# A 512-column bf16 product ahead of TensorE's waits in two layers, and full-width scores in one of them

**Profile.** The page is one execution under the profiler, slowest core; times in us unless marked ns, Lnnn a source line. Parts: engine busy times, 40 slices in busy tenths (PEclk is TensorE's granted clock), DMA queues, the critical chain, the costliest instruction groups (busy, mean ns, idle before and its releaser), DMA issues. The chain is left out here.

```text
span 1728.0 us, 34817 instructions
## 1 busy us (share of the span) xinstructions
PE 1278.4 (74%) x8832; PEld 1092.6 (63%) x8832; DVE 1009.4 (58%) x3802; ACT 733.2 (42%) x1694; POOL 813.7 (47%) x839
## 2 busy tenths in 40 slices
PE   3988888837777767349999995677763299999930
PEld 2777767726666666238888885455552289888920
DVE  1788888757776776335555553888884122222236
ACT  2555555515555555214444441433341155555510
POOL 3255555561355554614444443177776145445420
PEclk9999999968877788569999998766785599999965
DMA  6100000000000000145555653222211366666647
GB/s 157 24 1 0 0 0 0 1 1 1 16 30 28 26 25 27 41 128 193 195 199 189 200 192 112 61 75 73 72 39 38 106 218 220 220 219 224 219 128 203
DMA packets 134762, 168.55 MB, mean 98 GB/s; under 512 B 17584, under 2 KB 105520, under 8 KB 134704
## 3 DMA queue, kind: packets, MB, share of 16 engines
q1 hardware_dynamic: 98224, 122.49, 23.2%
q0 software_dynamic: 17408, 35.95, 6.0%
q10 hardware_dynamic: 19072, 9.46, 1.9%
HBM read 123.47 MB, written 44.37 MB: 97 GB/s over the span
## 5 line engine op out<-in xcount | busy, mean ns | idle before, releaser
L1588 POOL DMA_INDIRECT rows<-m_yb,m_dsti x288 | 276.6, 960 | 360.8 <-DVE m_dsti L1720 312.2
L1613 PE MATMUL psum<-m_xT,m_w 128*128 128x256 f32 (+1 forms) x864 | 200.7, 382 | 1.3 <-ACT m_xT L1654 1.3
L958 POOL DMA_INDIRECT dispatch<-a_flat,a1r_pos x128 | 129.8, 1014 | 110.6 <-DVE a1r_pos L939 68.7
L1613 PEld LDWEIGHTS psum<-m_xT,m_w 128*128 128x128 f32 (+1 forms) x864 | 149.5, 180 | 29.0 <-ACT m_xT L1654 1.9
L958 POOL DMA_INDIRECT dispatch<-g_flat,g1r_pos x128 | 133.3, 1041 | 65.3 <-issue 31.8
L1687 DVE TENSOR_TENSOR m_yb<-psum,m_w 128x256 f32<-128x256 f32 x72 | 30.6, 425 | 218.7 <-PE psum L1628 218.7
L1669 ACT ACTIVATE m_sg<-psum,m_w 128x256 f32<-128x256 f32 x288 | 117.9, 471 | 92.2 <-PE psum L1618 91.1
L1618 PE MATMUL psum<-m_xT,m_w 128*128 128x256 f32 x576 | 141.6, 390 | 8.0 <-ACT m_xT L1652 8.0
L1628 PE MATMUL psum<-m_w,m_sg 128*128 128x128 f32 x1152 | 140.5, 275 | 0.6 <-DVE m_yb L1687 0.6
L1662 ACT ACTIVATE m_sg<-psum 128x256 f32<-128x256 f32 (+1 forms) x216 | 78.9, 382 | 143.2 <-PE psum L1613 98.8
L1703 DVE TENSOR_TENSOR m_hT<-psum,m_sg 128x256 f32<-128x256 f32 (+1 forms) x216 | 88.4, 422 | 84.2 <-ACT m_sg L1662 81.6
(11 more groups left out here) (248 smaller groups left out, 2938.8 us busy)
## 6 DMA issues: line engine op xcount, KB each, us to landing
m_w<-in_c_wall SPq DMA_DIRECT2D x72, 578.0 KB, 3.5
m_w<-in_c_wall SPq DMA_DIRECT2D x72, 533.0 KB, 3.3
m_xg<-dispatch SPq DMA_DIRECT2D x144, 130.0 KB, 3.4
g1c_y<-rows SPq DMA_DIRECT2D x32, 256.0 KB, 3.1
fin_y<-rows ACTq DMA_DIRECT2D x32, 256.0 KB, 3.5
rows<-m_yb,m_dsti POOLq DMA_INDIRECT x288, 2.9
out<-x SPq DMA_DIRECT2D x16, 256.0 KB, 3.0
dispatch<-nobody SPq DMA_DIRECT2D x24, 130.0 KB, 6.2
```

The lines of the kernel that those rows point to most:

```text
L958: pool.indirect_dma_start(out=dest, out_offset=bass.IndirectOffsetOnAxis(ap=self.pos[:, k, p:p + 1], axis=0), in_=flat[:, p, :], in_offset ...
L1588: pool.indirect_dma_start(out=rows_out, out_offset=bass.IndirectOffsetOnAxis(ap=dsti[j][:, t:t + 1], axis=0), in_=yb[j][:, t, :], in_offse ...
L1613: i = pe.matmul(bank[0:cn, TILE * m:TILE * m + TILE], w[j][:, HID * m + c0:HID * m + c0 + cn], xT[j % 2][:, :], start=(m == 0), stop=True, ...
```

**Starting point.**

| what | value |
|---|---|
| time, median of 3 runs | 1733.55 us (1729.74 to 1735.61) |
| the profiled execution's own time | 1731.31 us |
| its span in the trace | 1728.0 us |
| its mean granted TensorE clock | 0.854 |
| TensorE matmul busy | 1278.4 us (74%) |
| VectorE busy | 1009.4 us (58%) |
| ScalarE busy | 733.2 us (42%) |
| GpSimd busy | 813.7 us (47%) |

**Task.**

```python
# attention with 4 heads, 2 key heads, then the router
h = _rmsnorm(x, ln1_w)
q, k, v = h @ wq.T, h @ wk.T, h @ wv.T          # heads of 32, q and k rotated
scores = einsum('bhtd,bhsd->bhts', q, k) / sqrt(HD); scores = where(causal, scores, -1e30)
y = softmax(scores) @ v
x = x + y @ wo.T
flat = _rmsnorm(x, ln2_w); probs = softmax(flat @ router_w.T); top_k(probs, 2)
...
# second graph layer, per frame of 64 nodes
h1, h2, h3 = inp @ W1, inp @ W2, inp @ W3
e = einsum('bnd,bmd->bnm', h1, h2)
e = leaky_relu(e, 0.2); e = where(adj > 0, e, -1e12)
h_prime = softmax(e) @ h3
return relu(h_prime)
```

**Change tried.** A helper `keep_warm` writes one product of 128 by 512 in bf16 into a PSUM bank, and nobody reads it. It is called in seven places of a group's step in the attention layer and in six of the second graph layer, each behind the wait for the bank and ahead of the wait for the operand; where the bank's wait stood behind the operand's, the two are exchanged. Beside that, the second graph layer's scores become four products of 128 by 128 that fill the bank, instead of eight of 64 by 64; only the two blocks of a frame with itself are read (`own`), so that the first two steps behind them, on ScalarE and on VectorE, become two operations each, of 64 partitions.

```diff
+
+    pe.matmul(bank[:, :], identb[:, :], bass.AP(identb, 0, [identb[:, :].ap[0], [0, 4], [1, 128]]),
+              start=True, stop=True, skip_group_check=True)
 
 
...
@@ -1071,9 +1077,10 @@
                 def head_T(i):
                     if not runs(i):
                         return
-                    pe.wait_ge(*h_ready.now(i, PG - 1))
                     if not isinstance(i, int) or i > 3:
                         pe.wait_ge(*fT_ready.before(i, turns=4))
+                    keep_warm(pe, bT, identb)
+                    pe.wait_ge(*h_ready.now(i, PG - 1))
                     for p in range(PG):
                         ins = pe.transpose(bT[:, 128 * p:128 * p + 128], h[:, p, :], ident[:, :])
                     ins.then_inc(pe_hT.sem, 1)
@@ -1081,9 +1088,10 @@
                 def project(i):
                     if not runs(i):
                         return
-                    pe.wait_ge(*hT_ready.now(i))
                     pe.wait_ge(*q_ready.before(i))
                     pe.wait_ge(*k_ready.before(i))
+                    keep_warm(pe, bP0, identb)
+                    pe.wait_ge(*hT_ready.now(i))
                     for p in range(PG):
                         out = P_BANKS[p // 2].rearrange("t (j p d) -> t j p d", j=4, p=2)[:, :, p % 2, :]
                         ins = pe.matmul(out, hT[:, 128 * p:128 * p + 128], wqkv[:, :].rearrange("c (j d) -> c j d", j=4),
@@ -1104,6 +1112,8 @@
                 def scores(i):
                     if not runs(i):
                         return
+                    pe.wait_ge(*pt_ready.before(i, 0))
+                    keep_warm(pe, bS0, identb)
                     pe.wait_ge(*q_ready.now(i, 1))
                     pe.wait_ge(*k_ready.now(i, 1))
                     for u in range(2):
@@ -1131,6 +1141,7 @@
                         return
                     pe.wait_ge(*x2_ready.before(i))
                     pe.wait_ge(*y_ready.before(i))
+                    keep_warm(pe, bO1, identb)
                     w = KV1 * (D1 + 1)
                     for u in range(2):
                         pe.wait_ge(*pt_ready.now(i, u))
@@ -1144,11 +1155,12 @@
                 def out_T(i):
                     if not runs(i):
                         return
-                    pe.wait_ge(*y_ready.now(i, 3))
                     if runs(i + 2):
                         pe.wait_ge(*hT_ready.now(i + 2))
                     else:
                         pe.wait_ge(*fT_ready.before(i, turns=2))
+                    keep_warm(pe, bT, identb)
+                    pe.wait_ge(*y_ready.now(i, 3))
                     for p in range(PG):
                         ins = pe.transpose(bT[:, 128 * p:128 * p + 128], y[:, p, :, :, :].rearrange("n r k d -> n (r k d)"),
                                            ident[:, :])
@@ -1157,6 +1169,7 @@
                 def out_product(i):
                     if not runs(i):
                         return
+                    keep_warm(pe, bO0, identb)
                     pe.wait_ge(*yT_ready.now(i))
                     for p in range(PG):
                         ins = pe.matmul(bO0[:, 128 * p:128 * p + 128], yT[:, 128 * p:128 * p + 128], wo[:, :],
@@ -1166,9 +1179,10 @@
                 def flat_T(i, b):
                     if not runs(i):
                         return
-                    pe.wait_ge(*flat_ready.now(i, PG - 1))
                     if runs(i + 1):
                         pe.wait_ge(*yT_ready.now(i + 1))
+                        keep_warm(pe, bT, identb)
+                    pe.wait_ge(*flat_ready.now(i, PG - 1))
                     for p in range(PG):
                         ins = pe.transpose(bT[:, 128 * p:128 * p + 128], flat[b][:, p, 0:C], ident[:, :])
                     ins.then_inc(pe_fT.sem, 1)
...
-        e_steps = sig("e_steps", 4)
+        e_steps = sig("e_steps", 5)
         rc_ready, o_ready, x3_ready = sig("rc_ready", 2), sig("o_ready", PG), sig("x3_ready")
         flat_ready = sig("flat_ready", PG)
         gate = sig("gate")
...
@@ -1822,6 +1836,10 @@
         pe_signals = [pe_xT, pe_h, pe_e, pe_pt, pe_o, pe_fT] + R.pe_signals
         bT, bH1, bH2, bH3, bE, bO0, bO1, bR = banks
 
+        def own(f):
+
+            return bE[64 * f:64 * f + 64, :].rearrange("n (p f m) -> n p f m", p=PG, f=2)[:, :, f, :]
+
         with nc.Block() as block:
             @block.gpsimd
             def _(pool):
@@ -1855,8 +1873,9 @@
                 def head_T(i):
                     if not runs(i):
                         return
+                    pe.wait_ge(*fT_ready.before(i, turns=3))
+                    keep_warm(pe, bT, identb)
                     pe.wait_ge(*xn_ready.now(i, PG - 1))
-                    pe.wait_ge(*fT_ready.before(i, turns=3))
                     for p in range(PG):
                         ins = pe.transpose(bT[:, 128 * p:128 * p + 128], xn[:, p, :], ident[:, :])
                     ins.then_inc(pe_xT.sem, 1)
@@ -1864,8 +1883,9 @@
                 def head_h(i):
                     if not runs(i):
                         return
+                    pe.wait_ge(*h12_ready.before(i))
+                    keep_warm(pe, bH1, identb)
                     pe.wait_ge(*xT_ready.now(i))
-                    pe.wait_ge(*h12_ready.before(i))
                     pe.matmul(bH1[:, :], w1[:, :], xT[:, :], start=True, stop=True).then_inc(pe_h.sem, 1)
                     pe.matmul(bH2[:, :], w2[:, :], xT[:, :], start=True, stop=True).then_inc(pe_h.sem, 1)
                     pe.wait_ge(*h3_ready.before(i))
@@ -1877,18 +1897,19 @@
                 def scores(i):
                     if not runs(i):
                         return
+                    pe.wait_ge(*pt_ready.before(i))
+                    keep_warm(pe, bE, identb)
                     pe.wait_ge(*h12_ready.now(i, 1))
-                    pe.wait_ge(*pt_ready.before(i))
-                    for fr in range(2 * PG):
-                        f, p = fr % 2, fr // 2
-                        t = slice(64 * fr, 64 * fr + 64)
-                        ins = pe.matmul(bE[64 * f:64 * f + 64, 64 * p:64 * p + 64], h1[:, t], h2[:, t],
-                                        start=(p == 0), stop=True, skip_group_check=True)
+                    for p in range(PG):
+                        t = slice(128 * p, 128 * p + 128)
+                        ins = pe.matmul(bE[:, t], h1[:, t], h2[:, t], start=(p == 0), stop=True, skip_group_check=True)
                     ins.then_inc(pe_e.sem, 1)
 
                 def probs_T(i):
                     if not runs(i):
                         return
+                    pe.wait_ge(*o_ready.before(i))
+                    keep_warm(pe, bO1, identb)
                     pe.wait_ge(*p_ready.now(i, 1))
                     for p in range(PG):
                         ins = pe.transpose(bE[:, 128 * p:128 * p + 128], pr[:, p, :, :].rearrange("n f m -> n (f m)"), ident[:, :])
@@ -1897,9 +1918,10 @@
                 def mix(i):
                     if not runs(i):
                         return
+                    pe.wait_ge(*o_ready.before(i))
+                    keep_warm(pe, bO0, identb)
                     pe.wait_ge(*pt_ready.now(i))
                     pe.wait_ge(*h3_ready.now(i))
-                    pe.wait_ge(*o_ready.before(i))
                     for u, bank in enumerate([bO0, bO1]):
                         for n in range(2):
                             p = 2 * u + n
@@ -1971,14 +1994,15 @@
                     if not runs(i):
                         return
                     act.wait_ge(*pe_e.now(i))
-                    act.wait_ge(*e_steps.before(i, 0))
-                    act.activation(e0[:, :, :].rearrange("n p m -> n (p m)"), bE[:, 0:PG * NODES], ACT.Copy, scale=0.2)\
-                       .then_inc(low_ready.sem, 1)
+                    act.wait_ge(*e_steps.before(i, 1))
+                    for f in range(2):
+                        r = slice(64 * f, 64 * f + 64)
+                        act.activation(e0[r, :, :], own(f), ACT.Copy, scale=0.2).then_inc(low_ready.sem, 1)
 
                 def exp(i):
                     if not runs(i):
                         return
-                    act.wait_ge(*e_steps.now(i, 3))
+                    act.wait_ge(*e_steps.now(i, 4))
                     act.wait_ge(*pe_pt.before(i))
                     for f in range(2):
                         r = slice(64 * f, 64 * f + 64)
@@ -2034,17 +2058,18 @@
                     if not runs(i):
                         return
 
-                    ev = bE[:, 0:PG * NODES].rearrange("n (p m) -> n p m", p=PG)
-                    dve.wait_ge(*low_ready.now(i))
                     dve.wait_ge(*e_steps.before(i))
-                    dve.tensor_tensor(e1[:, :, :], ev, e0[:, :, :], ALU.max).then_inc(e_steps.sem, 1)
-                    dve.wait_ge(*e_steps.now(i, 0))
+                    for f in range(2):
+                        r = slice(64 * f, 64 * f + 64)
```

(14 more changed lines are left out.)

**After the run.** Change in run time: +0.36%.

The changed kernel took 1739.57 us (median of 20 runs, 1734.88 to 1744.38) against 1733.72 us for the kernel before, a ratio of 1.0036 with a 95% interval of 1.0025 to 1.0046. It is slower by about 6 us. The profiled execution took 1735.6 us, with a span of 1733.6 us; the mean granted clock rose from 0.854 to 0.883.

What follows compares the result with a forecast made beforehand. VectorE was taken as the busiest engine in both layers, with TensorE holding it up much only in the attention layer. Terms of minus 4 plus 4 us and a slight lean to a better-held clock gave 1730 us, range 1714 to 1747.

Steps and rivals of the forecast that it cites:

- That VectorE bounds the graph layer and that the split costs 7 us: Graph layer: first softmax step becomes two operations of 64 partitions, giving bottleneck VectorE 16 times 0.42 us, plus 7 us.
- That the clock rises about half way: Attention layer: TensorE's clock, granted 0.83, rises about half way, as a product of some 0.38 us fills little of the gaps.
- That half the way up gives half the gain, minus 9 us in the attention layer,: Attention layer: of at most 14 us from faster mix products and 3.5 us from transposes, the half-way clock gives minus 9 us.
- The product ahead of the mix, plus 5 us,: Attention layer: the added product ahead of the mix lies on VectorE's waiting path, 16 times some 0.3 us, plus 5 us.
- The gain of 3 us in the graph layer: Graph layer: half of VectorE's 4.7 us wait comes back, with somewhat less slack around its neighbours, minus 3 us.
- The sum: Both layers: the terms add to minus 4 plus 4 us, with the forecast time put at 1730 us.
- a lean to faster: Whole kernel: a slight lean to a clock that holds better, giving 1730 us; faster by over 0.3% had chance 0.38.
- The strongest way to a slower end: Clock doesn't rise, added products run at the lower level, TensorE fills up: about 1748 us; slower overall had chance 0.29.

**Why the prediction was right or wrong.**

The main cause of the slowdown is one more operation on VectorE in each of the graph layer's 16 steps. Because the full-width scores leave the two frames' blocks in different columns for the two halves of the partitions, the maximum behind them became two operations of 64 partitions, 422 ns each, where one of 128 partitions took 425 ns. VectorE is the busiest engine of that layer (181.00 of 213.20 us before), and the extra work passed on in full: between the changed kernel and one in which VectorE and ScalarE read in one operation each, VectorE's busy time and the layer's span differ by the same 7.2 us, and VectorE's idle time is 30.7 us in both. With the full-width scores alone, and no added product, the kernel took 1.0028 times the time before and fifteen steps of the layer 220.1 instead of 213.2 us. With only the added products it took 1.0003 times the time before, and with the added and the wide products kept but one read instead of two it was again 1.0003. The added products (one of 128 by 512 in bf16, which nobody reads, ahead of each of TensorE's waits) raised the clock and gave nothing back that makes up for it.

In the Trainium skill, the page VectorE: DVE Perf Modes, section "Why `tensor_reduce` can't reduce along partition axis", says that each of the 128 partition lanes is a pipeline of its own that streams along the free dimension. By that an operation on half the lanes saves nothing, and the traces agree: 422 against 425 ns for the same 256 elements a partition.

- **That VectorE bounds the graph layer and that the split costs 7 us** was right. Forecast: 16 times 0.42 us. Measured: 6.9 us over fifteen steps with that part alone, 7.2 us between the changed kernel and the one with the reads joined.
- **That the clock rises about half way** was right as an average: 0.83 to 0.91 in the attention layer, 0.72 to 0.84 in the graph layer. It isn't a fixed property of the code: the kernel with the added products and the scores of before has the same attention layer, and its trace shows 0.85 there. The view of stretches shows both levels, 0.50 (1.2 GHz) and 1.00 (2.4 GHz).
- **That half the way up gives half the gain, minus 9 us in the attention layer,** is the first step that failed. It spread the low level evenly over all products of the mix (probabilities times v) and the transposes of q and k before it, and took VectorE's wait for them to shrink in the same measure. What counts is where the low level sits. Before, two kinds of step alternated in the middle of the layer, 41.1 us together: in one, TensorE ran the transposes and the mix at the low level and VectorE waited 4.82 us, in the other at the high level and it waited 1.92 us. After, the low level sat in one place of each step looked at, right behind TensorE's longest wait of 3.3 us, where the transposes run; VectorE waited 3.8 us in each, and two steps took 41.0 us. The transposes of q and k went from 328 to 360 ns in the mean while the mix went from 335 to 307 ns, and VectorE's wait for the mix rose from 51.3 to 55.7 us instead of falling. VectorE's idle time over the fifteen steps hardly moved, 74.4 to 75.6 us, since its other waits shrank. Filling TensorE's longest wait with seven products in place of one held the clock there and made the kernel 0.9962 times the time before. So the idea that a held clock pays was right; one product was too little for that wait.
- **The product ahead of the mix, plus 5 us,** was about right as a delay of the mix. In the changed kernel it puts 0.43 us at the low level between its start and that of the mix (558.85 to 559.28), with seven products at the other wait 0.21 us at the high level (557.35 to 557.56). The wait of 3.8 us adds up with it, as an estimate from the timelines: 1.92 us as at the high level, some 1.2 us for the slower transposes, 0.43 us for the product and some 0.2 us for the start of the mix. Without the product it would be about 3.4 us, the mean of the two kinds of step before (4.82 and 1.92 us). Sixteen times 0.43 us is 6.9 us of wait; how much of it reached the layer's length isn't shown, as no run took this product out alone. Forecast for the layer were minus 9 plus 5, so minus 4 us; measured, it is plus 1.0 us in the one trace. All products together left the layer at 282.6, 282.8 and 287.0 us in three kernels, against 281.8 and 280.5 us in two without them: no gain, perhaps a loss of 1 to 6 us.
- **The gain of 3 us in the graph layer** was too large. VectorE waited only 4.7 us for TensorE's mix there and still 4.4 us after, and the three kernels with the added products and one read took 212.0, 212.3 and 212.4 us against 213.2: about 1 us.
- **The sum** was minus 4 for the attention layer plus 4 for the graph layer, so nothing, and the forecast of 1730 us added a lean to faster that no row of the traces carried. With the terms as measured it is about zero or slightly more for the attention layer, minus 1 and plus 7 for the graph layer: plus 6 us, as measured. The time lay in the stated range; the direction was missed, because the one certain term (7 us of work on the engine that bounds a layer) was offset with two uncertain ones.
- **The strongest way to a slower end**, a clock that doesn't rise while TensorE fills up, was not what happened. The clock rose, and TensorE's busy time in the graph layer's fifteen steps stayed at 154 us with six more products a step.

In the Trainium skill, the page TensorE: Matmul & The Clock Gate, section "HAM oscillation — how this bites in real kernels", describes waits between bursts that throttle the clock so that the next burst starts cold. The stretches of the changed kernel agree, 1.00 up to the end of the wait of 3.31 us and 0.50 behind it. Those of the kernel before agree less: the same wait, of 3.38 us, was followed by 1.00 in one step (at 577.9 us), and in the step ahead of it the clock was at 0.50 from 552.3 us on, before the wait of 2.77 us that ended at 556.7 us. So the length of a wait alone didn't decide it here, and what did stays open.

**What to carry to other kernels.**

A rise of the mean granted clock is not yet a gain: look which products run at the low level, and whether the busiest engine waits for them. Products that nobody reads paid here only at the wait behind which the clock fell on the chain that VectorE waits for, and only when they filled more of it: one of 0.38 us in a wait of over 3 us gave nothing, and seven (1.67 us) gave about 7 us. Look also at what stands between such a product and the work behind it: the one ahead of the mix delayed it by 0.2 to 0.4 us. A layout that makes TensorE's output wider but its reader two half-height operations doubled that reader's time here, and it counted in full because the reader's engine was the bottleneck.

**What the runs showed of the hardware.**

- In these traces the place where the clock fell repeated with the loop, and it differed from kernel to kernel. In the kernel before, slow and fast steps alternated for several pairs (22.8 and 18.2 us) and in the changed kernel steps of 20.8 and 20.1 us did, with nearly the same sum of two steps, 41.0 to 41.1 us. The four starts below are of the kernel before (562.92, 581.18) and of the changed one (561.48, 581.60); the number in brackets is VectorE's wait.

```profile
562.92 0.26 DVE L1380 RECIPROCAL a_rc<-psum 128x16 f32<-128x16 f32 x1 [4.82 <-PE psum L1139]
581.18 0.26 DVE L1380 RECIPROCAL a_rc<-psum 128x16 f32<-128x16 f32 x1 [1.92 <-PE psum L1139]
```

```profile
561.48 0.26 DVE L1394 RECIPROCAL a_rc<-psum 128x16 f32<-128x16 f32 x1 [3.81 <-PE psum L1150]
581.60 0.26 DVE L1394 RECIPROCAL a_rc<-psum 128x16 f32<-128x16 f32 x1 [3.80 <-PE psum L1150]
```

- The same code of the attention layer took 282.6, 282.8 and 287.0 us over its fifteen steps in three kernels that differ only in a later layer, at a mean granted clock of 0.91, 0.91 and 0.85. Differences of a few us between single traces of such a layer are therefore no finding; the ratios over several runs are.
- Eight products of 64 by 64 and four of 128 by 128, of which only half is used, cost the same here: with all added products, the ratio was 1.0003 with the narrow ones and 1.0003 with the wide ones and the reads joined.
